# Half output products of the last two units: semaphore waits once per unit, in place of ahead of every matmul

### What does this kernel compute?

```python
xn = layernorm(x)                                  # (4, 256, 512)
zxbcdt = xn @ in_proj_w.T                          # gate 8192, x 8192, B and C 1024 each, dt 128
xBC = silu(conv4(xBC))                             # 4 taps along the tokens
y = (Y_diag + Y_off) + D * x                       # recurrence in 128 heads of 64, groups of 16 heads
y = y * silu(gate)
y = y * rsqrt(mean(y * y per group) + eps) * norm_w
s = y @ out_proj_w.T                               # (.., 8192) @ (8192, 512)
g = silu(ffn(xn))                                  # gate/up/down with ternary weights, 1792 wide
out = x + s * g
```

### What was edited?

`put_half` looks up the two items once. In the first half of the columns it calls `item` for both, ahead of everything else that it waits for; in the second half it takes the same buffers without a wait. The waits for the tiles of y of unit 15 stay in the first half and are gone in the second. The matmuls, their order and operands are the same, and nothing changes on another engine.

```diff
--- before.py
+++ after.py
@@ -1186,6 +1186,10 @@
                 def put_half(u, half):
 
                     yhi, ylo = (hh, hl) if u == UNITS - 1 else (yh, yl)
+                    if half == 0:
+                        parts = [item("o", u, p) for p in range(2)]
+                    else:
+                        parts = [(whi[PLACE[n] % NSPLIT], lo_ring[n % NRING]) for n in (AT["o", u, 0], AT["o", u, 1])]
                     if u == UNITS - 2 and half == 0:
                         pe.wait_ge(yl_done, UNITS - 1)
                         pe.wait_ge(gate_silu, UNITS)
@@ -1193,9 +1197,9 @@
                         pe.wait_ge(f_scaled, 1)
                     for m in range(3):
                         for t in range(UT):
-                            if u == UNITS - 1 and m != 1:
+                            if u == UNITS - 1 and half == 0 and m != 1:
                                 pe.wait_ge(last_yl_done if m else last_yh_done, t + 1)
-                            hi, lo = item("o", u, t // 2)
+                            hi, lo = parts[t // 2]
                             ws = slice(t % 2 * HID + half * HID // 2, t % 2 * HID + (half + 1) * HID // 2)
                             a, w = ((yhi, hi), (yhi, lo), (ylo, hi))[m]
                             last = pe.matmul(last_out[half], a[:, t, :], w[:, ws],
```

### What did one profiled run look like?

One profiled execution on the slowest core, in us unless ns is written; L12 is line 12 of the kernel. 1 busy time (PEld: TensorE's weight loads), 2 busy tenths in 40 slices (PEclk: granted clock), 3 DMA queues, 4 the chain that ended last, 5 costly groups with the idle time before them and its releaser, 6 DMA issues.

```text
span 314.1 us, 7806 instructions; the slowest of 8 cores (311.2 to 314.1 us)
## 1 busy us (share of the span) xinstructions
PE 301.9 (96%) x2292; PEld 266.6 (85%) x2292; DVE 244.2 (78%) x545; ACT 248.1 (79%) x432; POOL 248.6 (79%) x138
## 2 busy tenths in 40 slices
PE   5899899999999999999999999999999999999895
PEld 5889689888979889898989889898979899887574
DVE  3588697988875889669885888878887989689842
ACT  2357959999899978998799978997799968983130
POOL 3547569696999949994999949996999879995900
PEclk9799999999999999999999999999999999999995
DMA  7999999769993899979993999969992998000000
GB/s 166 318 355 296 314 353 332 254 205 348 288 344 123 277 320 233 335 249 290 326 337 148 279 313 330 347 187 295 326 341 58 330 310 305 7 1 2 3 0 33
DMA packets 19624, 75.98 MB, mean 242 GB/s; under 512 B 2176, under 2 KB 3328, under 8 KB 18304
## 3 DMA queue, kind: packets, MB, share of 16 engines
q1 hardware_dynamic: 17712, 64.41, 63.1%
q0 software_dynamic: 1728, 11.01, 11.6%
q10 hardware_dynamic: 144, 0.07, 0.1%
HBM read 75.15 MB, written 0.33 MB: 240 GB/s over the span
## 4 chain that ended last, share of the span: by engine, by line
PE 73%; DVE 9%; issue 6%; ACT 6%; POOL 3%; DMA 1%; DVEq 0%; ACTq 0%; POOLq 0%
PE p_x L1147 25%; PE p_g L1167 10%; PE p_o L1181 9%; PE p_y L1261 4%; PE p_y L1252 3%; PE p_bc L1279 3%; ACT w_hi L536 3%; PE p_bc L1127 3%; POOL w_lo L423 2%; PE p_x L1201 2%; PE p_bc L1201 2%; PE p_t_prev L1218 2%; PE p_bc L1130 2%; PE p_t L1225 2%; PE p_t L1218 1%
## 5 line engine op out<-in xcount | busy, mean ns | idle before, releaser
L423 POOL TENSOR_TENSOR w_lo<-w_raw,w_hi 128x1024 fp32r<-128x1024 f32 (+1 forms) x95 | 224.0, 2384 | 13.5 <-ACT w_hi L536 6.8
L536 ACT ACTIVATE w_hi<-w_raw 128x1024 fp32r<-128x1024 f32 (+1 forms) x95 | 95.6, 1046 | 4.0 <-DMA w_raw<-in_dt_w 4.0
L780 DVE SCALAR_TENSOR_TENSOR x_conv<-p_x,param_cols,x_conv 128x255 f32<-128x255 f32 (+2 forms) x192 | 77.6, 474 | 1.5 <-ACT x_conv L548 1.0
L1147 PE MATMUL p_x<-xn_hi,w_hi 128*128 128x256 f32 x256 | 75.0, 293 | 1.2 <-DVE w_lo L768 0.7
L1147 PE MATMUL p_x<-xn_hi,w_lo 128*128 128x256 f32 x256 | 72.4, 283 | 0.0
L1147 PE MATMUL p_x<-xn_lo,w_hi 128*128 128x256 f32 x256 | 72.3, 283 | 0.0
L1147 PEld LDWEIGHTS p_x<-xn_hi,w_hi 128*128 128x128 f32 x256 | 48.8, 191 | 2.4 <-issue 1.5
L1147 PEld LDWEIGHTS p_x<-xn_lo,w_hi 128*128 128x128 f32 x256 | 49.0, 192 | 0.1
L1147 PEld LDWEIGHTS p_x<-xn_hi,w_lo 128*128 128x128 f32 x256 | 48.9, 191 | 0.0
L548 ACT ACTIVATE x_conv<-p_x,param_cols 128x256 f32<-128x256 f32 x64 | 32.4, 556 | 6.0 <-PE p_x L1147 5.4
L579 ACT ACTIVATE decay<-decay,dt_by_token 128x128 f32<-128x128 f32 x104 | 31.7, 393 | 0.0
(11 more groups left out here) (209 smaller groups left out, 617.1 us busy)
## 6 DMA issues: line engine op xcount, KB each, us to landing
w_raw<-in_w_items SPq DMA_DIRECT2D x104, 512.0 KB, 11.9
decay<-cum_rows_dram SPq DMA_DIRECT2D x7, 1024.0 KB, 7.0
ffn_w<-in_gate_t POOLq DMA_DIRECT2D x4, 896.0 KB, 11.2
ffn_w<-in_up_t POOLq DMA_DIRECT2D x4, 896.0 KB, 11.3
ffn_w<-in_down_t POOLq DMA_DIRECT2D x3, 1024.0 KB, 11.2
ffn_scale<-in_gate_s SPq DMA_DIRECT2D x4, 224.0 KB, 14.6
x_tok<-in_x SPq DMA_DIRECT2D x2, 256.0 KB, 3.9
ffn_w<-in_down_t POOLq DMA_DIRECT2D x1, 512.0 KB, 9.8
```

The source lines that it names most:

```text
L423: pool.tensor_tensor(lo_ring[n % NRING][:, cs], raw(n)[:, cs], hi_of(n)[:, cs].bitcast(F32), ALU.subtract).then_inc(lo_pool, 1)
L536: act.activation(hi_of(n)[:, cs], raw(n)[:, cs], ACT.Copy).then_inc(hi_act, 1)
L780: dve.scalar_tensor_tensor(dst[:, s:], src[:, 0:n - s], cw[:, col, TAPS - 1 - s:TAPS - s], dst[:, s:], ALU.mult, ALU.add).then_inc(taps, 1)
L1147: last = pe.matmul(bank[:, t * T:(t + 1) * T], w[:, ks], a[:, k, :], start=k == 0 and m == 0, stop=k == KH - 1 and m == 2)
```

### What were the times without the change?

| | us |
|---|---|
| median of three timed runs | 313.92 (313.57 to 313.99) |
| the profiled execution | 315.61 |
| its span on the slowest core, 6 | 314.1 |
| spans of the eight cores | 311.2 to 314.1 |
| TensorE busy on core 6 | 301.9 (96%) |
| VectorE, ScalarE, GpSimd busy | 244.2, 248.1, 248.6 |

### Did it help?

Change in run time: -2.4%.

The changed kernel takes 306.91 us in the median of four runs (306.81 to 307.27), beside 313.96 for the kernel before on the same chip (313.57 to 315.23): 0.976 times its time, 95% interval 0.973 to 0.979, or 7.05 us less. The forecast was 307.0, between 306.3 and 309.0.

The account below looks back on a forecast made before the run. TensorE's sequencer was taken to bound the tail. With fewer waits and other engines' chains followed, VectorE ends the kernel at 305.1 instead of 311.99, 6.9 us less: 313.92 - 6.9 = 307.0 us, range 306.3 to 309.0.

Parts of the forecast that it names:

- What bounds the kernel: The tail from 296.88 us is bound by TensorE's sequencer, not its array; one more wait costs 0.11 us.
- The start: First half product after y_lo: two weight waits ahead of y's wait save 0.22 us, first matmul at 296.66.
- Unit 14: Its first twelve matmuls at 0.12 us end at 298.1, not 299.91; second half starts at 298.65, ends at 300.1.
- What is late next: ScalarE's copies of y's pieces follow its squares at 299.80; of 1.8 us gained only 0.5 go through.
- The single wait: Eight low matmuls in unit 15's first half: a step with one wait takes 0.12 us, possibly up to 0.24.
- TensorE's last result: Unit 15's first half ends near 302.1, the second after 1.44 us at 303.5, its last result at 303.8.
- VectorE: Its residual ends at 302.92, not 303.30; its closing pairs then end the kernel at 305.1 instead of 311.99.
- The store's collision: At the kernel's end the first store is one us ahead of the second, not four; cost 0 to 0.3 us.
- (a): Rival, chance 0.20: TensorE's lower clock in the last half adds up to 1.44 us, 308.3; over the last twenty, 309.2.
- (b): Rival, chance 0.07: removing a wait gives only its record's 0.051 us, not 0.11; 4.9 us in all, 309.0.
- (c): Rival, chance 0.04: the array sets the two-wait step of 0.24 us, so only 2.0 us go, 311.9.
- (d): Rival, chance 0.02 with the like: gathered wait for GpSimd's low parts delays unit 15; slower overall if over 9 us late.

Follow-up runs that it names:

- the doses: Changed kernel with one to four long-met waits put back ahead of matmuls of units 14 and 15: 314.89 us in one run, kernel before 314.15.
- the two single-unit experiments: Kernel before with waits gathered in one unit only: unit 14 alone 311.16 us, unit 15 alone 309.81, beside 314.15.
- the last versions: Changed kernel with residual's first product earlier (308.12 us), also ScalarE's copies ahead of squares (308.47), also variance partly early (306.46).
- two versions: Changed kernel with residual's first product and ScalarE's copies moved earlier, without (308.47 us) and with (306.46 us) part of the variance computed early.

### Why was the prediction right, point by point?

The forecast came out by the mechanism it named. Two of its points did not hold as they stand: the start was right for one core only, and a single wait does not ride along with its matmul.

*What bounds the kernel.* TensorE's sequencer did: the doses show 0.107 us for each wait from the second on, where the prediction had 0.11 from two step lengths. Its average of 0.25 over the first twelve steps holds one of the longer distances (0.26 between two wait records, 0.15 too long); the other two-wait steps are 0.23.

*The start.* Predicted 296.66; 294.82 + 1.84 = 296.66. This is the choice of core 6 as the measure, where the first half product came 0.47 after `y_lo`. On the other seven it came at 0.62, and the change brought 0.37 there and not 0.22. The end does not hang on it: with a start 0.58 later the tail was the same.

*Unit 14.* Steps of 0.12 predicted, 0.117 measured (295.37 to 296.31, eight steps). y's transposes were predicted for 298.1 and came at 298.15, the second half for 298.65 and came at 298.62, 0.15 behind the FFN row's end (295.94 + 0.69). The FFN row decides by little: the last transpose started at 296.64, and the product behind it 0.14 later, where TensorE's own step there is 0.11.

*What is late next.* ScalarE's first copy was predicted for 299.80 and came at 299.72, the low one for 300.40 and came at 300.35. Only 0.6 of the 1.8 us that the transposes gained went through to ScalarE's copies, where 0.5 had been said.

*The single wait.* The step of it was assumed to be 0.12. Met in a row it is 0.126, or 0.14 with a longer distance in the average. In the changed kernel itself the four low matmuls take 0.46 us (299.80 to 300.26), no more than without waits; the sequencer was ahead of the stream there, its last wait record being at 299.7. That a single wait rides along with its matmul, as the prediction read the Trainium skill, the rows deny: all eight have records. It costs little because it runs beside the stream.

*TensorE's last result.* Predicted 303.8; 301.78 + 1.84 = 303.62.

*VectorE.* The end of its last row was predicted for 305.1; 303.21 + 1.84 = 305.05. That VectorE ends the kernel was shown by the experiment that moved one of its operations and had TensorE as releaser again. The store's collision, costed at 0 to 0.3, was 0.03 in the median.

*Rivals.* (a) did not occur, the clock stayed at 1.00; before, the lower clock had cost nothing, as the two single-unit experiments show. What it would have cost the changed kernel was not met; the transposes at 0.21 us a step in place of 0.11 fit the doubling that (a) assumed. (b) and (c) fell with the doses. (d) did not occur: GpSimd's last low part ended at 296.12, 2.3 us ahead of unit 15's first matmul at 298.38.

What stays open is the body ahead of the tail. It varied by up to 3.6 us from core to core, and the changed kernel's median was 306.91, 308.63 and 308.04 us in three rounds with the same tail; no run was made to explain it, and it is why the last versions can't be told apart by time alone. The longer distances between wait records are open too.

### What carries over to other kernels?

Where small matmuls follow each other, look at the distance between their starts and compare it with the same shape elsewhere in the trace; a longer one with waits that are long satisfied is the sequencer's, and the waits belong outside the loop, once for each buffer. Ahead of a wait that comes late they are also free, but that is worth something only if nothing else is due there. Before counting the whole gain, follow the other engines' chains that ran beside the removed time: here three of them (the FFN row, by 0.03 us, ScalarE's copies and VectorE's residual) took over in turn, and while TensorE's last result came 7.3 us earlier, the end came 7.0 earlier.

### What did the runs show of the hardware?

A wait that had long been met held TensorE's sequencer for 0.106 us, though its record is 0.051 long, and 0.126 with the weight load and the matmul behind it.

At half the clock, four steps with two or three waits are as long as at the full one (1.06 and 1.05 us), while transposes without a wait take 0.21 us a step in place of 0.11; so a low granted clock in a stretch says nothing about its cost until the step length has been looked at.

GpSimd's power on 128 x 1 stands 768 times in the profiles of all runs. In 752 it takes 0.55 to 0.57 us; in the 16 that start during VectorE's addition of two SBUF tensors (lines 943 and 954), the last one on each core of two versions, it takes 0.90 or 0.91. In both versions it ends 0.41 us after that addition does (302.29 against 301.88, 302.96 against 302.55). The Trainium skill (SBUF — State Buffer, SBUF: two separate sides) says of the port pair shared by the two that whichever starts first holds it for its whole instruction and the other is blocked; the two distances agree with it. The low parts that run beside the power in the changed kernel read one of their inputs from PSUM, and there it takes 0.55. No run varied that alone.
